# State-space row normalization: eight ScalarE operations with scale and shift in place of two GpSimd passes

## The diff under test

GpSimd's `end` is gone, and with it the two passes. VectorE takes the reciprocal root between the two products of the next batch's first pair, where it stood after `angles(1)` and the wait for the store of `XS`, and it also computes a shift, minus the mean times the reciprocal root. ScalarE, which had computed the root, goes on at once with eight operations `x * rl + shift`, one for each chunk of 256 values.

```diff
--- before.py
+++ after.py
@@ -1199,6 +1199,7 @@
         stats = sb("stats", [P, NT, 6])
         mv = sb("mv", [P, NT, 2])
         rl = sb("rl", [P, NT, 1])
+        shift = sb("shift", [P, NT, 1])
         PS = ctx.enter_context(nc.psum_tensor("s_PS", [P, 8 * 512], F32))[:, :]
         ps = [PS[:, i * 512:(i + 1) * 512] for i in range(8)]
         GB = [PS[:, i * 1024:(i + 1) * 1024].rearrange("p (h b) -> p h b", h=2)[:, :, 0:2 * (N + P)]
@@ -1427,7 +1428,7 @@
                 ins.then_inc(s["own_pool"], 1)
                 pool.wait_ge(s["own_pool"], own.next())
                 pool.sem_inc(s["signed"], 1)
-                norm, Ud, wer, Yr, xsb, lnr = cur(pool, "bc_normed", "U_done", "we_ready", "Y_ready", "XS_loaded", "LN_ready")
+                norm, Ud, wer, Yr, xsb = cur(pool, "bc_normed", "U_done", "we_ready", "Y_ready", "XS_loaded")
 
                 def stage(p, q):
                     u = U[:, :, bass.ds(16 * p, 16)].rearrange("p c (h d) -> p c h d", d=HD)
@@ -1460,17 +1461,6 @@
                     for q in range(2):
                         stage(q, q)
 
-                def end():
-
-                    pool.wait_ge(s["LN_ready"], lnr.next())
-                    pool.sem_inc(apart, 1)
-                    pool.tensor_tensor(xin[:, :, :], xin[:, :, :], mv[:, :, 0:1].broadcast_to([P, NT, D]), ALU.subtract)\
-                        .then_inc(s["own_pool"], 1)
-                    pool.wait_ge(s["own_pool"], own.next())
-                    pool.sem_inc(apart, 1)
-                    pool.tensor_tensor(xin[:, :, :], xin[:, :, :], rl[:, :, :].broadcast_to([P, NT, D]), ALU.mult)\
-                        .then_inc(s["res"], 1)
-
                 def body(b, more):
                     with loop(pool, GROUPS - 1, (Yr, 2)) as m:
                         pairs(m, False)
@@ -1483,10 +1473,9 @@
                     pairs(GROUPS - 1, True)
                     if more:
                         begin()
-                    end()
 
                 begin()
-                batches(pool, body, (norm, 1), (Ud, 1), (wer, 1), (Yr, PAIRS), (xsb, 16), (lnr, 1), (own, 1))
+                batches(pool, body, (norm, 1), (Ud, 1), (wer, 1), (Yr, PAIRS), (xsb, 16))
 
             @block.tensor
             def _(pe):
@@ -1732,9 +1721,9 @@
 
             @block.scalar
             def _(act):
-                (tr, zr, absr, ltk, Dcr, wea, bcs, vt, anr, Gr, Lr, Yr, gr, gTr, var) = cur(
+                (tr, zr, absr, ltk, Dcr, wea, bcs, vt, anr, Gr, Lr, Yr, gr, gTr, var, lnr) = cur(
                     act, "transposed", "z_ready", "dt_raw", "Ltok_ready", "Dc_ready", "we_arg", "bc_sum", "vT_ready",
-                    "angle_ready", "G_ready", "L_ready", "Y_ready", "g_ready", "gT_ready", "var")
+                    "angle_ready", "G_ready", "L_ready", "Y_ready", "g_ready", "gT_ready", "var", "LN_ready")
                 own = Cursor(act, s["own_act"])
                 act.wait_ge(s["const"], 1)
                 act.wait_ge(s["cdma"], 8 * 16)
@@ -1843,6 +1832,10 @@
                     if done:
                         act.wait_ge(s["var"], var.next())
                         act.activation(rl[:, :, :], mv[:, :, 1:2], ACT.Sqrt, bias=eps5[:, 0:1]).then_inc(s["std"], 1)
+                        act.wait_ge(s["LN_ready"], lnr.next())
+                        for c in range(NT):
+                            ins = act.activation(xin[:, c, :], xin[:, c, :], ACT.Identity, bias=shift[:, c, :], scale=rl[:, c, :])
+                        ins.then_inc(s["res"], 1)
 
                 def body(b, more):
                     pairs(True, False)
@@ -1855,7 +1848,7 @@
                 between(False, True)
                 batches(act, body, (tr, 4), (zr, 8), (absr, 1), (ltk, 1), (Dcr, 1), (wea, 1), (bcs, 1), (vt, 8),
                         (anr, GROUPS + 1), (Gr, 4 * PAIRS), (Lr, 4 * PAIRS), (Yr, PAIRS), (gr, 1), (gTr, 8),
-                        (var, 1), (own, GROUPS + 3))
+                        (var, 1), (lnr, 1), (own, GROUPS + 3))
 
             @block.vector
             def _(dve):
@@ -1875,7 +1868,7 @@
                 dve.tensor_copy(par[:, :, 1:N], par[:, :, 0:1].broadcast_to([H, 2, N - 1])).then_inc(s["own_dve"], 1)
                 dve.wait_ge(s["own_dve"], own.next())
 
-                OWN = 34
+                OWN = 35
                 dve.sem_inc(s["W_ready"], 2)
                 dve.sem_inc(s["combined"], 1)
                 dve.wait_ge(s["signed"], 1)
@@ -2102,16 +2095,20 @@
                             ins = dve.bn_aggr(mv[:, c, :], stats[:, c, :])
                         ins.then_inc(s["var"], 1)
                     if more:
-                        for v in (0, 2):
-                            products(0, 0, v)
-                            sums(0, v)
+                        products(0, 0, 0)
+                        sums(0, 0)
+                    if done:
+                        dve.wait_ge(s["std"], std.next())
+                        step(dve.reciprocal(rl[:, :, :], rl[:, :, :]))
+                        dve.scalar_tensor_tensor(out=shift[:, :, :], in0=mv[:, :, 0:1], scalar=-1.0, in1=rl[:, :, :],
+                                                 op0=ALU.mult, op1=ALU.mult).then_inc(s["LN_ready"], 1)
+                    if more:
+                        products(0, 0, 2)
+                        sums(0, 2)
                         dve.wait_ge(s["rep1"], rep[1].base + rep[1].n + 128)
                         angles(1)
                         dve.wait_ge(s["XS_stored"], xss.next(16))
                         dve.sem_inc(apart, 1)
-                    if done:
-                        dve.wait_ge(s["std"], std.next())
-                        dve.reciprocal(rl[:, :, :], rl[:, :, :]).then_inc(s["LN_ready"], 1)
 
                 def body(b, more):
                     pairs(0, True, False)
```

## The program it belongs to

```python
def _layernorm(x, axis=-1, eps=1e-05):
    m = jnp.mean(x, axis=axis, keepdims=True)
    v = jnp.var(x, axis=axis, keepdims=True)
    return (x - m) / jnp.sqrt(v + eps)
```

## The kernel as it stood

| what | value |
|---|---|
| time, median of 3 runs | 6319.26 us (6318.66 to 6326.13) |
| the profiled execution: its own time | 6320.65 us |
| its span in the profile | 6318.8 us |
| mean granted TensorE clock | 0.872 |
| busy in the span | PE 80%, DVE 69%, ACT 43%, POOL 19% |
| GpSimd subtraction, 128x2048, x4 | 3606 / 3607 / 3607 ns (min / median / max) |
| VectorE's two products (L1902) beside the passes at boundary 1 | 3.26 and 4.62 us |
| GpSimd multiplication, 128x2048, x4 | 3602 / 4153 / 4266 ns |

### One profiled run, no edit

One profiled execution on the slowest core, in us unless ns is written; L12 is line 12 of the kernel. 1 busy time (PEld: TensorE's weight loads), 2 busy tenths in 40 slices (PEclk: granted clock), 3 DMA queues, 4 the chain that ended last, 5 costly groups with the idle time before them and its releaser, 6 DMA issues. The chain is left out here.

```text
span 6318.8 us, 143584 instructions
## 1 busy us (share of the span) xinstructions
PE 5043.5 (80%) x47932; PEld 3253.4 (51%) x47932; DVE 4382.2 (69%) x8850; ACT 2715.4 (43%) x4034; POOL 1175.1 (19%) x2987
## 2 busy tenths in 40 slices
PE   4888788788878779769967995897699576786799
PEld 2555555455555545445644664565456434444455
DVE  4887788698788835478758765876687465666455
ACT  2554454455445412135633662464356443453421
POOL 2101110100111100104411440243044211221100
PEclk8888788888878889879978996998799788988999
DMA  3443444244244320010101101010101111111300
GB/s 80 96 95 78 108 97 109 79 95 99 72 117 97 85 57 14 27 41 26 28 24 39 29 22 51 20 27 19 47 25 27 43 61 55 47 49 64 99 14 14
DMA packets 216452, 359.42 MB, mean 57 GB/s; under 512 B 59492, under 2 KB 129140, under 8 KB 214660
## 3 DMA queue, kind: packets, MB, share of 16 engines
q1 hardware_dynamic: 215940, 352.58, 21.0%
HBM read 131.84 MB, written 66.65 MB: 31 GB/s over the span
## 5 line engine op out<-in xcount | busy, mean ns | idle before, releaser
L963 ACT ACTIVATE n_PT<-n_PS 128x1024 f32<-128x1024 f32 (+1 forms) x768 | 776.7, 1015 | 319.8 <-PE n_PS L865 146.6
L1021 DVE TENSOR_REDUCE n_mp<-n_PS 128x1 f32<-128x512 f32 (+3 forms) x1536 | 738.7, 550 | 111.6 <-PE n_PS L817 76.8
L728 POOL TENSOR_SCALAR_AFFINE_SELECT n_PT<-n_PT 128x256 f32<-128x256 f32 (+2 forms) x2048 | 652.5, 346 | 857.3 <-ACT n_PT L963 811.6
L1524 PE MATMUL s_PS<-s_RX,s_RB 64*128 64x192 f32 x4096 | 566.9, 434 | 137.8 <-DVE s_E L1918 71.2
L1524 PEld LDWEIGHTS s_PS<-s_RX,s_RB 64*128 64x128 f32 x4096 | 467.6, 253 | 269.4 <-issue 172.0
L1021 DVE TENSOR_REDUCE a_mp<-a_PS 128x1 f32<-128x512 f32 (+3 forms) x768 | 381.2, 551 | 187.1 <-PE a_PS L817 167.5
L1762 ACT ACTIVATE s_E<-s_PS 128x512 f32<-128x512 f32 x512 | 277.8, 595 | 441.1 <-PE s_PS L1513 440.5
L252 PE MATMUL m_ps<-m_xT,m_W 128*128 128x512 f32 x1024 | 464.5, 596 | 2.5 <-DVE m_Wd L431 2.5
L817 PE MATMUL n_PS<-n_KT,n_QT 112*128 112x512 bf16 (+3 forms) x1536 | 424.7, 339 | 45.2 <-DVE n_mp L1021 17.5
L1918 DVE TENSOR_TENSOR s_E<-s_E,s_PS 128x512 f32<-128x512 f32 x512 | 333.2, 681 | 176.9 <-ACT s_Btok L1773 174.7
L883 PE MATMUL n_PS<-n_PT,n_Vst 128*9 128x128 f32 x12288 | 418.5, 277 | 37.1 <-POOL n_PT L728 27.0
(11 more groups left out here) (482 smaller groups left out, 10263.8 us busy)
## 6 DMA issues: line engine op xcount, KB each, us to landing
s_CS<-s_AK SPq DMA_DIRECT2D x1024, 128.0 KB, 2.4
s_tauB<-s_tau_rows SPq DMA_DIRECT2D x272, 128.0 KB, 2.5
n_QT<-n_mst SPq DMA_DIRECT2D x128, 128.0 KB
n_q_parts<-n_QpT SPq DMA_DIRECT2D x48, 256.0 KB
n_QT<-n_q_parts SPq DMA_DIRECT2D x128, 96.0 KB
s_DR<-s_decays SPq DMA_DIRECT2D x512, 3.0 KB
s_DW<-s_decays SPq DMA_DIRECT2D x512, 3.0 KB
s_xs_rows<-s_Y SPq DMA_DIRECT2D x4, 2048.0 KB, 8.1
```

The source lines that it names most:

```text
L728: return self.pool.affine_select(out=x, in_=x, compare_op=ALU.is_ge, fill=0.0, base=base, pattern=[[0, n] for n in shape[:-1]] + [[sign, s ...
L963: act.activation(self.PT[g % 2][:, u, 0:n], self.ubuf(at)[:, 0:n], ACT.Exp).then_inc(self.s["P_taken"], 1)
L1021: ins = dve.tensor_reduce(self.mp[:, k0 // 4, 0, i:i + 1], bank[:, col:col + kn * P], AX, ALU.max)
L1524: mm = pe.matmul(GB[1 - k % 2][:, hh, c, :], RB[q][r, t:t + P], RX[q][r, 2 * k + c, :], start=True, stop=True)
```

## On the chip

Change in run time: -0.40%.

The changed kernel takes 6296.71 us (median of 5 runs, 6291.77 to 6302.68), the kernel before in the same comparison 6321.36 us (5 runs, 6318.66 to 6326.69): 24.65 us less. The ratio is 0.9960, with a 95% interval from 0.9947 to 0.9973. The profiled execution of the changed kernel took 6302.68 us, the slowest of its five, with a span of 6300.8 us and a mean granted clock of 0.876 (0.872 before).

What follows compares the result with a forecast made beforehand. The prediction took batch boundaries to be bound by GpSimd's passes slowing VectorE and holding SyncE: 24 us there plus 4 us at the stage's end, 28 us, less 1 or 2 given back, for 6292 us, range 6282 to 6305.

Steps and rivals of the forecast that it cites:

- The chain that it named as the main one: Batch boundaries: GpSimd's passes hold SyncE's store, delaying sine and cosine copies; VectorE resumes 8.3 us earlier, 24 us over three.
- the end of the stage: State-space stage's end: two 3.6 us passes become 3 us of ScalarE and 0.3 us of shift, saving 4 us, all exposed.
- gave 1 or 2 us back: Whole kernel: 1 or 2 us of the 28 us sum returned to a less idle TensorE at mean granted clock 0.872.
- inside, not additional: Batch boundary: 5.3 us of VectorE products slowed beside GpSimd adds no separate gain, as the copies come last.
- The price of ScalarE's part: Batch boundary: eight 128x256 operations at 0.37 us, about 3 us, fit ScalarE's 3.93 us idle time before the first copy.
- The rival in which these operations run late into the first pair's copies and the granted clock falls: Boundary gain eaten later over the four batches, about 6325 us; chance 0.08 for within 0.2%, 0.02 for slower.
- The early reciprocal: First pair at boundaries: delays second products by 1 us, hidden by the XS store wait at two boundaries of three.

## Afterwards

### Why the prediction came out right, and where it was off

The prediction was 6292 us, range 6282 to 6305, faster; 6296.7 us was measured. The chain that it named as the main one was right; that the time came out so close was in part luck. The forecast added up 28 us for the three boundaries between batches and the end of the stage, and gave 1 or 2 us back. The traces show 31.6 us there, and the kernel's time fell by only 24.65 us. Measured again on another occasion, the same kernel took 6305.1 us, just outside the range, 13.3 us less than the kernel before beside it. Below, a boundary is measured from the start of the last statistics operation to VectorE's first product of the third pair, where VectorE goes on after the copies of sines and cosines.

**Main cause: SyncE was held by the normalization.** Before, at the first boundary, the rows' store was issued 21.9 us after the statistics, behind two GpSimd passes, and SyncE waited for its landing and two more sets of loads before it could copy the first group's sines and cosines, 30.4 us after the statistics; VectorE sat idle 5.40 us for them and went on at 39.21 us. Now the store is issued after 9.6 us, the copies after 22.3 us, as soon as the sines are made, and VectorE goes on at 29.95 us. With everything as changed but the store issued after the sines, at 22.2 us, VectorE went on at 39.41 us, and the kernel took 6321.5 us where it took 6305.1 us without that and the kernel before 6318.4 us. The prediction had named this chain and priced it at 8.3, 8.3 and 7.5 us, 24 us; the three boundaries gave 9.26, 10.09 and 8.99 us, 28.3 us. It had the issue of the copies right: 22.1 us after the statistics by its numbers, 22.26 us measured. What it mis-sized is the time from there on, which it took over unchanged: at the first boundary the eight copies took 8.8 us from the first issue to the last landing before, and 6.9 us now. By the forecast VectorE goes on at 30.9 us; the copies had landed at 29.2 us, and VectorE's own work set the 29.95 us.

**The contention between GpSimd and VectorE: the claim "inside, not additional" was half right.** The prediction held that the 5.3 us by which GpSimd's passes lengthen two VectorE products are hidden, as the copies come last. With the hold in place that is so: passes and late store together made the three boundaries only 2.2 us longer than the late store alone. But once the copies are early they are no longer last, if by little: in the changed kernel they have landed 0.8, 0.9 and 0.6 us before VectorE goes on. VectorE's own chain (weights, then TensorE, ScalarE's exponentials, the next scores and their copies) comes last, and with two passes put back over a tile that nobody waits for, the three boundaries were 11.2 us longer than in the changed kernel. By that run, a change that only freed SyncE and kept GpSimd at work would have gained 17 of the 28 us at the boundaries. The step did no harm to the forecast because the change removes both.

**The price of ScalarE's part was too low.** The prediction took 0.37 us for a 128x256 operation from a copy out of PSUM, 3 us for eight. The operation with a scale and a bias for each row took 585 ns, eight in a row 4.04 us, and a table load of 1.28 us, which stood there before the change too, lies between them and the first copy. It did not matter at boundary 1, but narrowly: ScalarE had 0.20 us left before the first copy's data was ready. It mattered at the stage's end, where 4 us were forecast and 3.30 us came. The rival in which these operations run late into the first pair's copies and the granted clock falls did not come about: the granted clock of the state-space stage was 0.84, and 0.83 before.

**The early reciprocal costs a little less than was said.** The prediction took 1 us, hidden at two boundaries of three. VectorE waited 0.37 us for the root and took 0.2 us each for the reciprocal and the shift. At boundaries 1 and 2 the wait for the store of `XS` still came last (1.92 and 2.08 us idle); at boundary 3, where it was to cost 1 us, the first weights came 0.58 us later after the statistics. That early place is what the gain hangs on: with the reciprocal behind that wait the eight operations ran in front of the copies that VectorE needs, its first weights waited 5.79 us at the first boundary, the three boundaries were 16.7 us longer, and the kernel took 6316.5 us. Whether the early place alone, with the two passes left on GpSimd, would have given much of the gain was not run.

**What was not forecast is how little of it the total shows.** The mechanism is worth 31.0 to 32.6 us in three pairs of traces, and 30.5 us was measured with the state-space stage alone (2259.8 to 2229.3 us). The whole kernel gained 24.65 us in one comparison and 13.3 us in another, where the prediction gave 1 or 2 us back. The second comparison's interval runs from 8 to 20 us, so scatter of the totals alone does not make up for the rest. It is not given back by the loops of pairs behind the boundaries: from the third pair's state to the last, summed over the three batches, they take 1181.2 and 1191.3 us in two traces of before and 1186.5 and 1182.9 us in two of the changed kernel.

Behind the state-space stage there is a sign of it. From that stage's end to the start of the last stage, all unchanged work, the kernel before took 3675.9 and 3681.6 us, the changed kernel 3682.4 and 3683.1 us. Of the variants of the changed kernel, the one with the two GpSimd passes put back on a spare tile took 3685.3 us, with the store late 3679.0 us, with both 3678.3 us, and with the reciprocal and the shift late 3686.5 us. The four traces with shortened boundaries (87.6 to 104.3 us in the sum) took 3682.4 to 3686.5 us, the four with the long ones (115.5 to 118.7 us) 3675.9 to 3681.6 us: no overlap, and 5.6 us between the means. So the later stages probably return some of the gain. Four traces of each are few for that, 5.6 us are not the 18 us that are missing in the second comparison, and by what mechanism it would happen stays open.

### What to carry to other kernels

Look at what stands behind a slow pass in the queue of the engine that issues the transfers: here a store that nobody was in a hurry for held back copies that the next loop needed, and the pass cost more through that than through its own length. When one of two parallel chains is shortened, price the second as well, since it is the new limit. If work moves to another engine, its place in that engine's order can be worth more than its duration (16.7 of the 28.3 us hung on it here), and a duration should be taken from the same form of operation, with its scale and bias operands.

### What the runs showed of the hardware

A GpSimd pass that reads two operands from SBUF slows a VectorE operation that also reads two tiles from SBUF from 1.28 to 4.62 us, while VectorE operations beside the same pass that take one operand from PSUM are not slowed at all. The kernel before, VectorE's timeline, with GpSimd's first pass from 665.23 to 668.84 and the second from 669.34 to 673.38:

```profile
665.45 1.29 DVE L1918 TENSOR_TENSOR s_E<-s_E,s_PS 128x512 f32<-128x512 f32 x2 [0.40 <-issue]
666.65 3.26 DVE L1902 SCALAR_TENSOR_TENSOR s_RB<-s_VT,s_bias,s_CS 128x1024 f32<-128x1024 f32 x1
```

The two weights take 1.29 us together, as they do in the changed kernel (1.28). The product behind them takes 3.26 us, and the one beside the second pass, which starts at 669.84, 4.62 us. In every trace with these passes, at all three boundaries, the slowed product ended 1.08 us after the end of the GpSimd pass during which it had begun. As it takes 1.28 us alone, it made almost no headway while the pass ran; read so, a pass costs such an operation about what is left of the pass when the operation begins. The Trainium skill, page "GPSIMD Engine Reference", section "Key points", says that GpSimd shares its SBUF interfaces with VectorE and contends with VectorE instructions that have two SBUF inputs; the trace agrees, with these numbers, and the two passes on a spare tile show the same 4.62 us.

A table load of ScalarE takes 1283 ns each time it stands in these traces. The Trainium skill, page "ScalarE: Activation LUTs", section "What ACT_TABLE_LOAD costs", gives the same 1283 ns for the load itself. The square root behind the load at 657.89 began at 659.18, right at its end. The identity operation ran behind the square root without a load; the copy behind it had one in front, at 664.02.
